# A two-layer graph network on one core: a reordered dense loop, and half of the edge differences moved to TensorE

**Trace summary.** One profiled execution on the slowest core, in us unless ns is written; L12 is line 12 of the kernel. 1 busy time (PEld: TensorE's weight loads), 2 busy tenths in 40 slices (PEclk: granted clock), 3 DMA queues, 4 the chain that ended last, 5 costly groups with the idle time before them and its releaser, 6 DMA issues. The chain is left out here.

```text
span 3844.5 us, 65867 instructions
## 1 busy us (share of the span) xinstructions
PE 3095.0 (81%) x14210; PEld 2219.5 (58%) x14210; DVE 3150.5 (82%) x9459; ACT 2430.8 (63%) x6300; POOL 3036.2 (79%) x3463
## 2 busy tenths in 40 slices
PE   3999999999999999999998598888998000377777
PEld 2666666666666666666665477777777000244444
DVE  5999998999999999989997688888888555677776
ACT  3888888888898888888887355555555333111110
POOL 4999999999999999989996566666665577677777
PEclk8999999999999999999999777788877555678788
DMA  4776776677777767766775455555555588677775
GB/s 124 254 255 247 259 255 246 250 255 257 253 254 257 254 248 257 256 246 248 256 256 198 123 183 191 191 183 186 187 181 169 186 284 280 244 243 248 249 248 183
DMA packets 243906, 878.81 MB, mean 229 GB/s; under 512 B 51561, under 2 KB 55499, under 8 KB 218712
## 3 DMA queue, kind: packets, MB, share of 16 engines
q1 hardware_dynamic: 177592, 726.01, 52.9%
q0 software_dynamic: 66208, 151.80, 12.8%
HBM read 312.76 MB, written 568.62 MB: 229 GB/s over the span
## 5 line engine op out<-in xcount | busy, mean ns | idle before, releaser
L805 PE MATMUL ps_y<-w_ya,h0t 128*128 128x256 f32 x3136 | 712.9, 380 | 3.9 <-DVE ps_y L567 3.9
L781 PE MATMUL ps_z<-h1t,w 128*128 128x512 f32 x1568 | 708.1, 594 | 0.0
L805 PEld LDWEIGHTS ps_y<-w_ya,h0t 128*128 128x128 f32 x3136 | 582.7, 191 | 76.4 <-DVE ps_y L567 4.1
L710 ACT ACTIVATE n<-x,nb,r 128x256 f32<-128x256 f32 x784 | 406.5, 589 | 179.9 <-DVE nb L542 179.8
L667 POOL TENSOR_TENSOR nd<-xg,beta_b 128x512 f32<-128x512 f32 x392 | 490.4, 1268 | 0.0
L781 PEld LDWEIGHTS ps_z<-h1t,w 128*128 128x128 f32 x1568 | 283.8, 191 | 282.9 <-issue 282.9
L632 POOL TENSOR_TENSOR r<-ve,neg_half 128x4 f32<-128x4 f32 x392 | 401.5, 1024 | 30.7
L731 ACT ACTIVATE nd<-xg,nb,r 128x256 f32<-128x256 f32 x784 | 404.0, 586 | 28.7 <-DVE nb L572 28.7
L1064 POOL DMA_INDIRECT ndg<-nodes,index x197 | 198.0, 1005 | 265.3 <-DVE x1e L1285 181.5
L1757 ACT ACTIVATE ut<-h2ps_t 128x512 f32<-128x512 f32 x100 | 57.2, 596 | 462.4 <-PE h2ps_t L1776 462.2
L561 DVE SCALAR_TENSOR_TENSOR x<-ps_y,ry,nd 128x256 f32<-128x256 f32 x784 | 339.9, 475 | 2.1 <-POOL ry L632 2.1
(11 more groups left out here) (298 smaller groups left out, 7403.8 us busy)
## 6 DMA issues: line engine op xcount, KB each, us to landing
nodes<-nd SPq DMA_DIRECT2D x196, 1024.0 KB, 3.9
xg<-in_x SPq DMA_DIRECT2D x196, 512.0 KB, 6.4
rows<-n SPq DMA_DIRECT2D x196, 512.0 KB, 4.7
out_x<-og SPq DMA_DIRECT2D x196, 512.0 KB, 6.4
partial<-acc SPq DMA_DIRECT2D x49, 544.0 KB
x_slots<-x1e SPq DMA_DIRECT2D x49, 512.0 KB
rows<-n1e SPq DMA_DIRECT2D x49, 512.0 KB, 5.5
h1own<-rows SPq DMA_DIRECT2D x49, 512.0 KB, 5.5
```

Source lines behind the costliest of these rows:

```text
L710: last = nc.scalar.activation(n1[c][:, t, 0:D], x1[c][:, t, :], ACT.Relu, bias=nb1[c % 2][:, t:t + 1], scale=r1[c % 2][:, t:t + 1])
L781: last = nc.tensor.matmul(ps_z[m][:], w_12[:, k, m * P:(m + 1) * P], h1t[c % 2][:, k, :, :].rearrange("p t n -> p (t n)"), start=k == 0, s ...
L805: last = nc.tensor.matmul(o, h0t[c % 2][:, h * HT + t, k, :], w_sum[:, k, :], start=False, stop=t == HT - 1 and k == K - 1, skip_group_che ...
```

**Timings so far.**

- time, median of 3: 3845.67 us (3844.02 to 3847.59)
- the profiled execution's own time: 3846.2 us
- its span: 3844.5 us
- granted TensorE clock over the span: 0.878
- busy in the span: TensorE, VectorE, ScalarE, GpSimd: 81%, 82%, 63%, 79%

**Task.**

```python
h = jnp.maximum(_layernorm(x, axis=-1), 0.0)
x = x + _L0_gnn_ref(h, edge_index, W, a_src, a_dst, bias_gat, W_res, b_res, gamma, beta)   # attention
h = jnp.maximum(_layernorm(x, axis=-1), 0.0)
x = x + _L1_gnn_ref(h, edge_index, W1, b1, W2, b2, prelu_a)                                # two GCN convolutions

# attention, with a self-loop at every node
h = (x @ W).reshape(n, H, C)                       # H = 4, C = 64
e = leaky_relu(al_src[src] + al_dst[dst], 0.2)
alpha = ee / (denom[dst] + 1e-16)                  # softmax over the edges of one dst
out = segment_sum(h[src] * alpha[:, :, None], dst)
y = out.reshape(n, H * C) + bias_gat + x @ W_res + b_res
return gamma * (y - mu) * rsqrt(var + 1e-5) + beta
```

**Change tried.** In the dense stage VectorE computes x1's second half after `nb0`, then at once x1's statistics and moments (before, the output's add stood between x1 and its statistics, and `zt` between the statistics and the moments). GpSimd takes `r1` ahead of its beta add instead of behind it, and issues a step's tag DMAs at the end of the step instead of at its beginning. In the attention stage VectorE subtracts two of the four columns; for the other two TensorE makes the transposed difference in PSUM from two matmuls, one with the identity and one with its negative. GpSimd's gathers wait for the transposes of the block that held the buffer before, no longer for its subtraction.

```diff
 # dense stage, VectorE
+                def x1_tiles(g, c, h):
+                    dve.wait_ge(yg_ready, 2 * g + h + 1)
+                    for t in range(HT):
+                        ...
+                    last.then_inc(x1_half[h], 1)
...
-                        for h in range(2):
-                            dve.wait_ge(yg_ready, 2 * g + h + 1)
-                            for t in range(HT):
...
-                            if h == 0:
-                                dve.wait_ge(x1_half[0], g + 1)
-                                nc.vector.tensor_copy(bank_tiles(0), bias_tiles).then_inc(seeded[0], 1)
+                        x1_tiles(g, c, 0)
+                        dve.wait_ge(x1_half[0], g + 1)
+                        nc.vector.tensor_copy(bank_tiles(0), bias_tiles).then_inc(seeded[0], 1)
                     if runs(i, 1, G):
...
                         nc.vector.scalar_tensor_tensor(nb0[c % 2][:], mv0[c % 2][:, :, 0], -1.0, r0[c % 2][:],
                                                        ALU.mult, ALU.mult).then_inc(nb0_ready, 1)
+                    if runs(i, 3, G):
+                        g, c = i - 3, (b - 3) % U
+                        x1_tiles(g, c, 1)
+                        dve.wait_ge(x1_half[1], g + 1)
+                        after(dve, x1_moments, g)
+                        for t in range(T):
+                            nc.vector.bn_stats(bs1[:, t, :], x1[c][:, t, :]).then_inc(x1_stats, 1)
+                        dve.wait_ge(x1_stats, (g + 1) * T)
+                        after(dve, nb1_ready, g - 1)
+                        nc.vector.memset(held[:, 0:1], 0.0)
+                        for t in range(T):
+                            last = nc.vector.bn_aggr(mv1[c % 2][:, t, :], bs1[:, t, :])
+                        last.then_inc(x1_moments, 1)
                     if runs(i, 6, G):
...
-                        for t in range(T):
-                            nc.vector.bn_stats(bs1[:, t, :], x1[c][:, t, :]).then_inc(x1_stats, 1)
                     if runs(i, 5, G):
...
-                        for t in range(T):
-                            last = nc.vector.bn_aggr(mv1[c % 2][:, t, :], bs1[:, t, :])
-                        last.then_inc(x1_moments, 1)
 # dense stage, GpSimd
                 def step(i, b):
-                    tag_step(i)
                     if runs(i, 5, G):
...
+                    if runs(i, 3, G):
+                        g, c = i - 3, (b - 3) % U
+                        pool.wait_ge(x1_moments, g + 1)
+                        after(pool, n1_ready, g - 1)
+                        after(pool, r1_ready, g)
+                        inv_sd(r1[c % 2][:], mv1[c % 2][:, :, 1], i, 0, r1_ready, eps)
                     if runs(i, 0, G):
...
                         last.then_inc(xb_ready, 1)
-                    if runs(i, 3, G):
...
-                        inv_sd(r1[c % 2][:], mv1[c % 2][:, :, 1], i, 0, r1_ready, eps)
...
                         inv_sd(r0[b % 2][:], mv0[b % 2][:, :, 1], i, 2, r0_ready, eps)
+                    tag_step(i)
 # attention stage
+                    nc.vector.tensor_scalar(neg_ident[:], ident[:], -1.0, None, ALU.mult)
+                ON_PE = 2
...
-                            after(pool, diff_ready, i - 1)
+                            after(pool, t_ready, Q * (i - 1))
                             gather_node(i, b, 0)
...
-                            nc.vector.tensor_tensor(diff[q][:], hs[q][:], nd[b][:, :, 0, :], ALU.subtract
-                                                    ).then_inc(diff_ready, 1)
+                            nc.vector.tensor_tensor(diff[q][:, ON_PE:Q, :], hs[q][:, ON_PE:Q, :],
+                                                    nd[b][:, ON_PE:Q, 0, :], ALU.subtract).then_inc(diff_ready, 1)
...
                     def turn_in(g, b, c):
                         q = b % 2
-                        pe.wait_ge(diff_ready, g + 1)
+                        if c >= ON_PE:
+                            pe.wait_ge(diff_ready, g + 1)
                         after(pe, ht_ready, Q * g + c - 1)
-                        for k in range(K):
-                            nc.tensor.transpose(ps_t[c % 2][:, k * P:(k + 1) * P], diff[q][:, c, k * P:(k + 1) * P], ident[:])
+                        if c < ON_PE:
+                            for k in range(K):
+                                of = ps_t[c % 2][:, k * P:(k + 1) * P]
+                                nc.tensor.matmul(of, hs[q][:, c, k * P:(k + 1) * P], ident[:], start=True, stop=False)
+                                nc.tensor.matmul(of, nd[b % U][:, c, 0, k * P:(k + 1) * P], neg_ident[:], start=False, stop=True)
+                        else:
+                            for k in range(K):
+                                nc.tensor.transpose(ps_t[c % 2][:, k * P:(k + 1) * P], diff[q][:, c, k * P:(k + 1) * P], ident[:])
                         for k in range(K):
                             last = nc.tensor.transpose(ps_t[c % 2][:, (K + k) * P:(K + k + 1) * P],
                                                        nd[b % U][:, c, 0, k * P:(k + 1) * P], ident[:])
...
                         if runs(i, 1, S):
                             g = i - 1
+                            pe.wait_ge(hs_got[(b - 1) % 2], 64 * (b_count(i, b, 1, 2) + 1))
+                            pe.wait_ge(nd_got[(b - 1) % U], 64 * (b_count(i, b, 1) + 1))
```

More of the change, by code:

```diff
@@ L105, in gat_then_gcn_kernel @@
         before = sb(top, "before", [P, P])
+        neg_ident = sb(top, "neg_ident", [P, P])
         with ExitStack() as st, nc.Block() as block:
@@ L536, in _ @@
             def _(dve):
+                def x1_tiles(g, c, h):
+                    dve.wait_ge(yg_ready, 2 * g + h + 1)
+                    for t in range(HT):
+                        u = h * HT + t
+                        last = nc.vector.scalar_tensor_tensor(x1[c][:, u, :], ps_y[h][:, t * D:(t + 1) * D],
+                                                              ry[c % 2][:, u:u + 1], nd[c][:, u, 1, :],
+                                                              ALU.mult, ALU.add)
+                    last.then_inc(x1_half[h], 1)
                 def step(i, b):
@@ L550, in step @@
                                                     ).then_inc(yg_ready, 1)
-                    if runs(i, 3, G):
-                        g, c = i - 3, (b - 3) % U
                         dve.wait_ge(ry_ready, g + 1)
```

**Effect.** The kernel now needs 3.0% less time.

| | before | after |
|---|---|---|
| time, median | 3845.20 us (3844.02 to 3847.59, 4 runs) | 3731.47 us (3720.89 to 3733.79, 4 runs) |
| ratio after to before | | 0.9698 (95% interval 0.9679 to 0.9717) |
| span of the profiled execution | 3844.5 us | 3719.2 us |
| granted TensorE clock over the span | 0.878 | 0.917 |

The kernel became 3.0% faster, about 114 us.

The account below looks back on a forecast made before the run. GpSimd, which waits for nobody, was taken to pace the dense stage (0 us); in the edge stage VectorE bounds only full-clock blocks. With -14 us for the subtraction and +9 us for TensorE, -5 us: 3841 us, between 3805 and 3866.

Parts of the forecast that it names:

- the shorter subtraction: Edge stage: halving VectorE's 1.20 us subtraction saves 0.55 us in full-clock blocks, some 25 times: -14 us.
- the dense stage at 0 us: Dense stage, 196 groups: GpSimd waits for nobody and its work stays as it is, so 0 us changes.
- VectorE's wait for the power `r1`: Dense stage: `nb1` waits 124.9 us over 172 groups; this wait should go and move to `ry`.
- The risk that x1's moments come too late for GpSimd: Dense stage: moments later than GpSimd is free for `r1`; 0.15 us per group over 196 groups makes it 3870 us.
- the added TensorE work: Edge stage: four more 128-column matmuls a block, 0.12 us each at full clock; about 0.35 us, 25 times: +9 us.
- the clock taken as given: Edge stage, 49 blocks: full-clock and half-clock blocks alternate; only the full-clock ones, some 25, gain from the subtraction.
- a change of pattern: Edge stage: a changed clock pattern could move the time either way by more; no size given.

**Why the prediction was wrong.**

**The main cause.** The kernel is 114 us (3.0%) faster because TensorE's clock no longer falls to 1.2 GHz in every second block of the attention stage. Before, TensorE waited 2.55 us in such a block for ScalarE's copy and 0.75 us for VectorE, and the logits products behind these waits ran at half clock; blocks took 15.7 and 18.4 us in turn. The matmuls that make the differences of two columns fill the first wait. The granted clock in 660 us of the stage went from 0.80 to 1.00, and a block takes 14.35 us. What shows that it is the added work: the kernel before with nothing changed but transposes issued again for nothing, 12 in a block, took 3772.5 us (ratio to before 0.9812), at a clock of 0.96. With the matmuls added and VectorE's subtraction left at its full length it took 3758.5 us (0.9762), at 0.99; by the ratios that is some 91 of the 117 us that the attention part of the change alone gained (0.9695, 3728.2 us). With the shorter subtraction and no added work it was 3809.5 us (0.9909), at a clock of 0.84.

**Right in the sum, in part wrong in the wait: the dense stage at 0 us.** The prediction said that VectorE's wait for the power `r1` would go and move to the power `ry`, since GpSimd waits for nobody and keeps its pace. GpSimd's adds stayed 10.33 to 10.35 us apart, and the attention part alone, at 3728.2 us, gave the whole gain. The wait of 124.9 us for `r1` went, but only 13.4 us of waiting for `ry` came; some 50 us stand in `nb` itself, the VectorE instruction that had waited, which takes 0.454 us in place of 0.163 and ends together with GpSimd's add. The risk that x1's moments come too late for GpSimd did not come true: they end at 1008.14, and GpSimd is free at 1009.10.

**Right in size: the shorter subtraction.** The prediction said that halving VectorE's subtraction saves 0.55 us in a block at full clock. With the added TensorE work in both, blocks at full clock from end to end took 14.89 us with the long subtraction and 14.35 with the short one, 0.54 us. It counted that for 25 blocks, 14 us; since nearly all blocks are now at full clock it holds for the 48 intervals between 49 blocks, 26 us.

**Wrong: the added TensorE work, in size and in sign.** The prediction took four more matmuls of 0.12 us in a block, 0.5 us, and charged 9 us for them, as if ScalarE's copy would wait for them. In the trace each of the eight new products is two instructions of 0.11 us, and four transposes of one instruction go: 16 - 4 = 12 more, 1.33 us. The 128x256 products from which the 0.12 us were estimated are two instructions each as well: 3.70 us for 16 instructions are 0.46 us for each of 8 products, and half of that is 0.23 us. The 0.12 us is half of one instruction. Nor did ScalarE's copies wait longer for TensorE: 6.8 us in 660 us of the stage before, 2.6 us after. The Trainium skill, "FP8 and Floating Point Precision", section "TensorE Precision Notes", says that true FP32 takes four passes through the array; if a pass takes one cycle for each of 128 columns at 2.4 GHz, that makes 0.21 us, an estimate from that page, and the trace's 0.22 us agrees. The size mattered: with four more transposes in a block (0.44 us, about what the prediction had counted) and nothing else changed the kernel took 3848.2 us (1.0011), at a clock of 0.82.

**Wrong above all: the clock taken as given.** The prediction saw that blocks alternate between full and half clock, priced the change in both kinds, and kept the pattern; it named a change of pattern only as a risk without a size. But the pattern hung on TensorE's wait in the very place where the change adds work, and it was the largest sum in sight. The trace before held most of it: VectorE waited 80.8 us in 25 blocks for logits. By blocks, a pair of a full-clock and a half-clock block averaged (15.69 + 18.44) / 2 = 17.07 us a block against 14.89 at full clock with the same subtraction, 2.18 us in 48 intervals, 105 us. With the 26 us of the subtraction that makes 131; measured from the first block's softmax to the last, it was 120.6, as the first blocks before were already faster and a few after were slower. The Trainium skill, "TensorE: Matmul & The Clock Gate", section "HAM oscillation — how this bites in real kernels", describes a loop in which the wait of each turn makes the next one start at the low clock. The end of the half-clock blocks when the wait was filled agrees with it; but there TensorE waits for a DMA and every turn starts at the low clock, here it waited for ScalarE and only every second turn did.

**What stays open.** With repeated transposes the clock held less well than with the new matmuls in as many instructions (0.96 against 0.99, 8 blocks of 48 over 16.5 us against 2, 3772.5 against 3758.5 us), with the same idle times in the blocks looked at. The kind of work is not the only difference: with the matmuls, two columns do not wait for VectorE's subtraction, and GpSimd's gathers wait for the transposes. The Trainium skill says in "TensorE: Matmul & The Clock Gate", section "Part 4: PE-mode transpose", that transposes do not count as TensorE being busy in the same way; the direction agrees, but here transposes alone, among the kernel's matmuls, brought the clock from 0.80 to 0.96. One profile of each is thin ground for 6 blocks. The shorter subtraction without added work gained 34 us, more than its 0.54 us on full-clock blocks; it also left fewer blocks over 16.5 us (18 against 23). That kernel, too, has the earlier start of two columns and the changed gathers, and none of the three was tried by itself. Why `nb` ends with GpSimd's add was not tried either.

**What to carry to other kernels.**

Where a loop's rows show the granted clock switching between two levels, price the switch first: compare the time of a turn at full clock with the average turn, or, where no turn is at full clock from end to end, add up what another engine waits for the products that came late. Then look at where TensorE stands still ahead of the fall; work moved from a busy engine into that wait can be worth more than the time it takes off the other engine. A wait that ends earlier buys nothing if another engine sets the pace: here GpSimd, which repeats its work every 10.33 us with some 0.5 us of gaps.

**What the runs showed of the hardware.**

- Work that computes nothing can make a kernel faster: 12 repeated transposes of 0.11 us in each of 49 blocks took 71 us off 3843 (ratio 0.9812), while the granted clock in the stage rose from 0.80 to 0.96.
- TensorE's clock fell after waits of 2.55 and 0.75 us in a block in which it was otherwise busy; with 0.6 and 0.73 us in their place most blocks ran at 2.4 GHz (granted clock 0.96 and 0.99 over 660 us). With 2.12 and 0.73 us it fell as well.
- A 128-column FP32 matmul is two instructions in the trace and takes 0.22 us at full clock, twice a transpose of the same size.
- VectorE's 128x4 instruction `nb`, 0.163 us on average before, took 0.454 us when it came during GpSimd's 128x512 adds, and ended within 0.05 us of them in 170 of 173 groups.
